# Attention inside a four-layer kernel: expert weights' preparation and the output projection in one block, softmax inverses spread by matmul, row mask in the maximum

**Profile.** How to read it: one execution, slowest core, us unless ns; L and a number is a source line. 1 busy time by engine, 2 the same in 40 slices (tenths; PEclk the granted TensorE clock), 3 DMA queues, 4 the chain that set the end, 5 groups by cost and what they waited for, 6 DMA issues and landing times. The chain is left out here.

```text
span 2574.1 us, 47582 instructions
## 1 busy us (share of the span) xinstructions
PE 2334.5 (91%) x12710; PEld 1773.7 (69%) x12712; DVE 1497.5 (58%) x3155; ACT 977.3 (38%) x2202; POOL 1094.5 (43%) x993
## 2 busy tenths in 40 slices
PE   7969998996756999999999779999989998999998
PEld 5855455443535989989989648888855664788886
DVE  6336556663566555555555457999256665655554
ACT  3114555453254444444444342222255553312221
POOL 3128888776002666666667501111166663000000
PEclk9978999998866999999999879999999999999999
DMA  5458999996355999999999834447499761000001
GB/s 178 122 175 311 346 338 329 341 326 252 116 204 145 245 283 281 258 265 273 271 263 221 149 129 148 168 163 232 141 217 225 166 151 38 13 25 25 25 9 66
DMA packets 263307, 491.18 MB, mean 191 GB/s; under 512 B 31889, under 2 KB 149137, under 8 KB 253458
## 3 DMA queue, kind: packets, MB, share of 16 engines
q1 hardware_dynamic: 197202, 272.17, 34.9%
q0 software_dynamic: 62976, 212.42, 29.4%
q10 hardware_dynamic: 3024, 5.29, 0.6%
HBM read 592.96 MB, written 198.79 MB: 308 GB/s over the span
## 5 line engine op out<-in xcount | busy, mean ns | idle before, releaser
L1431 PE MATMUL m_ps_u<-m_ring,m_xT_hi 128*128 x1280 | 370.4, 350 | 0.2 <-issue 0.2
L1399 POOL DMA_INDIRECT expert_sum<-x_res,token_of x160 | 257.1, 1607 | 182.9 <-DMA expert_sum<-x_res,token_of 66.3
L808 ACT ACTIVATE probs<-ps_c 128x512 f32<-128x512 f32 (+3 forms) x384 | 179.1, 491 | 208.7 <-PE ps_c L741 102.7
L1431 PEld LDWEIGHTS m_ps_u<-m_ring,m_xT_hi 128*128 128x128 f32 x1280 | 236.7, 190 | 1.2 <-issue 0.6
L1431 PE MATMUL m_ps_u<-m_ring,m_xT_lo 128*128 x640 | 216.9, 339 | 0.0
L1392 POOL DMA_INDIRECT m_xg<-x_rows,token_of x160 | 172.5, 1078 | 100.6 <-issue 92.3
L709 PE MATMUL ps_r<-k_st,q_st 96*128 96x512 f32 (+3 forms) x384 | 163.8, 433 | 53.4 <-DVE neg_max L838 22.4
L1878 PE MATMUL s_ps<-s_x_hi,s_w_hi 128*128 128x512 f32 x512 | 199.7, 390 | 1.6 <-POOL s_w_lo L1848 1.6
L1878 PE MATMUL s_ps<-s_x_lo,s_w_hi 128*128 128x512 f32 x512 | 199.3, 389 | 0.0
L1878 PE MATMUL s_ps<-s_x_hi,s_w_lo 128*128 128x512 f32 x512 | 199.2, 389 | 0.0
L2647 DVE TENSOR_TENSOR x_res<-f_ps_o,x_res 128x512 f32<-128x512 f32 x176 | 109.3, 684 | 143.4 <-PE f_ps_o L2540 143.4
(11 more groups left out here) (357 smaller groups left out, 5782.0 us busy)
## 6 DMA issues: line engine op xcount, KB each, us to landing
m_ring<-w_split SPq DMA_DIRECT2D x160, 1536.0 KB
m_ring<-w_split SPq DMA_DIRECT2D x160, 768.0 KB
w_split<-e_gu_parts POOLq DMA_DIRECT2D x32, 1536.0 KB
proj<-s_out SPq DMA_DIRECT2D x32, 1024.0 KB, 4.0
e_raw_gu<-w_experts POOLq DMA_DIRECT2D x32, 768.0 KB
w_split<-e_dn_parts POOLq DMA_DIRECT2D x32, 768.0 KB
e_raw_dn<-w_experts POOLq DMA_DIRECT2D x32, 512.0 KB
q_st<-q_parts SPq DMA_DIRECT2D x32, 256.0 KB
```

The costliest lines, as they stand in the source:

```text
L808: nc.scalar.activation(probs[a][j % RING][:, :width], ps_c[(j * BATCH + a) % BUFS][:, :width], ACT.Exp, scale=SCALE).then_inc(exp_done, 1)
L1399: pool.indirect_dma_start(acc[j % 2], rows_at(j), y[j % TURNS], None, bounds_check=PADDED - 1, oob_is_err=True, compute_op=ALU.add).then_i ...
L1431: last = nc.tensor.matmul(ps_u[b % 2][:, :W_UP], x[b % 2][:, k, :], ring[:, first + k * GU_ROW:][:, bass.ds(place, W_UP)], start=(n == 0), ...
```

**Old kernel.**

- median of 3 runs: 2577.18 us (2575.45 to 2577.74)
- profiled execution: 2575.64 us, span 2574.1 us
- TensorE busy: 2334.5 us (91%)
- VectorE, ScalarE, GpSimd busy: 1497.5, 977.3, 1094.5 us
- DMA: 491.18 MB, mean 191 GB/s
- heads (`attend`): about 180 to 625 us of the span
- output projection: about 631 to 700 us

**Computes.**

```python
q = jnp.einsum('btc,hcd->bhtd', x, Wq) + bq[None, :, None, :]      # k and v likewise
scores = jnp.einsum('bhtd,bhsd->bhts', q, k) * scale
causal = jnp.triu(jnp.full((Tn, Tn), neg, dtype=scores.dtype), k=1)
probs = jax.nn.softmax(scores + causal, axis=-1)
y = jnp.einsum('bhts,bhsd->bhtd', probs, v)
y = y.transpose(0, 2, 1, 3).reshape(Bn, Tn, H * D)
return y @ Wo + bo
```

**Modification.** One block now holds `attend` and `output_projection`, so that GpSimd may still be splitting experts' weights while the projection runs. ScalarE copies the values, not GpSimd. GpSimd splits `wo` in two halves, after the first two heads and before the last two. The loops over heads of the other engines are written out. Queries have three buffers, and the DRAM layout of queries and keys makes each half one contiguous row; outputs are stored by halves. Diagonal row scores are masked by VectorE: one instruction adds the mask and reduces. The inverses are spread by a matmul with a 0/1 matrix, straight into PSUM, where VectorE multiplies them with `y`; steps of the projection have rings of three buffers.

```diff
 def attention(...)
-    qk = {n: nc.dram_tensor(f"{n}_parts", (HEADS, 2, DH, N_TOK), F32).ap() for n in "qk"}
+    qk = {n: nc.dram_tensor(f"{n}_parts", (HEADS, 2, DH, 2, BATCH, GROUP), F32).ap() for n in "qk"}
...
+        block = ctx.enter_context(nc.Block())
...
 def attend(...), GpSimd
-            def take_v(it, e):
-                u = unit(it, e)
-                if not (isinstance(it, int) and it == 0):
-                    pool.wait_ge(pv_done, (u - 1) * PER_UNIT + BATCH * RING)
-                    pool.sem_inc(turns_begun, 1)
-                nc.gpsimd.tensor_copy(v_pair[e][:, :, :DH], v_rows[:, :, bass.ds(u * DH, DH)]).then_inc(v_ready, 1)
...
+            def split_wo(half):
+                ks = slice(half * KD // 2, (half + 1) * KD // 2)
+                pool.wait_ge(wo_loaded, half * 16 + 16)
...
+                nc.gpsimd.tensor_copy(wo_hi[:, ks, :], raw_wo[:, :, :]).then_inc(wo_split, 1)
...
             body(0, False)
+            split_wo(0)
             with pool.Fori(1, BODIES - 1) as it:
                 body(it, False)
+            split_wo(1)
             body(BODIES - 1, True)
-            pool.wait_ge(wo_loaded, 16)
...
 SyncE
+            for u in range(HEADS):
...
+                if u + E < HEADS:
+                    sp.wait_ge(cols_done, u * PER_UNIT + 8 * BATCH)
+                    load_k(u + E, 0)
+                store_y(u, 0)
+                if u + E < HEADS:
+                    sp.wait_ge(cols_done, (u + 1) * PER_UNIT)
+                    load_k(u + E, 1)
+                store_y(u, 1)
+                if u + Q_BUFS < HEADS:
+                    for half in range(2):
+                        load_q(u + Q_BUFS, half)
...
 TensorE, rows
-                if diagonal:
-                    last = nc.tensor.matmul(ps[:, w - P:w], ident_bf[:, :], mask[:, :], start=False, stop=True)
...
 ScalarE
+            def take_v(u):
+                if u >= E:
+                    act.wait_ge(pv_done, (u - 1) * PER_UNIT + BATCH * RING)
+                nc.scalar.copy(v_pair[u % E][:, :, :DH], v_rows[:, :, u * DH:(u + 1) * DH]).then_inc(v_ready, 1)
...
+                        if j == 5 and E <= unit(it, e) + 1 < HEADS:
+                            take_v(unit(it, e) + 1)
...
 VectorE
-                nc.vector.tensor_reduce(dst, ps_r[n % BUFS][:, :w], AX.X, ALU.max, negate=True).then_inc(max_done, 1)
+                if c + w == (tb + 1) * P:
+                    nc.vector.tensor_tensor_reduce(ps_r[n % BUFS][:, :w], ps_r[n % BUFS][:, :w], mask[:, HALF - w:], -1.0, -NEG, ALU.add, ALU.min, dst).then_inc(max_done, 1)
+                else:
+                    nc.vector.tensor_reduce(dst, ps_r[n % BUFS][:, :w], AX.X, ALU.max, negate=True).then_inc(max_done, 1)
...
-                if half == 0:
-                    dve.wait_ge(y_stored, (u + 1) * 64)
+                dve.wait_ge(y_stored[half], (u + 1) * 64)
...
 def output_projection(...), TensorE
+            def spread_inverse(n):
...
+                nc.tensor.matmul(ps_n[n % BUFS][:, :], of_head[:, k * P:(k + 1) * P], of_chunk[g % 2][:, :, :].rearrange("p c t -> p (c t)"),
+                                 start=True, stop=True).then_inc(spread, 1)
...
+            pe.wait_ge(wo_split, 4)
+            for n in range(len(STEPS)):
+                pe.wait_ge(lo_done, n + 1)
                 for s in range(SUB):
+                    project_tile(n, s)
+                if n + BUFS < len(STEPS):
+                    spread_inverse(n + BUFS)
...
 ScalarE
+            def take_chunks(g):
...
+                for c in range(PER_GROUP):
+                    nc.scalar.activation(of_chunk[g % 2][:, c, :], sums[:, :], ACT.Copy, scale=in_chunk[:, g * PER_GROUP + c:g * PER_GROUP + c + 1]).then_inc(chunk_taken, 1)
...
 VectorE, divide
-                nc.vector.tensor_tensor(y[g % 2][:, k, :], y[g % 2][:, k, :], inv[g % 2][:, k, :], ALU.mult).then_inc(y_ready, 1)
+                dve.wait_ge(spread, n + 1)
+                nc.vector.tensor_tensor(ps_n[n % BUFS][:, :], y[n % Y_BUFS][:, :], ps_n[n % BUFS][:, :], ALU.mult).then_inc(y_ready, 1)
```

More of the change, by code:

```diff
@@ L234, in attention @@
         norm_and_project(nc, x_in, x_res, x_loaded, ident, w, b_qk, b_v, bo, qk, v_rows)
[L235 to L238, removed]
+        sb = lambda n, s, dt=F32: ctx.enter_context(nc.sbuf_tensor(n, s, dt))
+        wo_hi, wo_lo = sb("wo_hi", [P, KD, D], F32R), sb("wo_lo", [P, KD, D], F32R)
+        raw = [sb(f"e_raw_gu{x}", [P, W_GU]) for x in range(2)], [sb(f"e_raw_dn{x}", [P, W_RAW - W_GU]) for x in range(2)]
+        parts = [sb(f"e_gu_parts{x}", [P, 2 * W_GU], F32R) for x in range(2)], sb("e_dn_parts", [P, 3 * D], F32R)
+        in_chunk, in_head, of_head = sb("o_in_chunk", [P, P // HEADS]), sb("o_in_head", [P, HEADS]), sb("o_of_head", [P, D])
+        sem = semaphores(ctx, nc)
+        block = ctx.enter_context(nc.Block())
+        wo_split = sem("wo_split")
+        attend(nc, block, sem, qk, v_rows, yT, all_sums, w_raw, w_split, raw, parts, wo, wo_hi, wo_lo, wo_split)
+        output_projection(nc, block, sem, x_res, ident, yT, all_sums, wo_hi, wo_lo, wo_split, in_chunk, in_head, of_head)
 def norm_and_project(nc, x_in, x_res, x_loaded, ident, w, b_qk, b_v, bo, qk, v_rows):
@@ L488, in _, with attend @@
                     add_v(n // V_EVERY)
-def attend(nc, qk, v_rows, yT, all_sums, w_raw, w_split, wo, wo_hi, wo_lo):
+def attend(nc, block, sem, qk, v_rows, yT, all_sums, w_raw, w_split, raw, parts_of, wo, wo_hi, wo_lo, wo_split):
     E = 2
@@ L505, in attend @@
     RING = 4
+    Q_BUFS = 3
     BUFS = 3
@@ L537, in attend @@
         gu_split, dn_split = sem("e_gu_split"), sem("e_dn_split")
-        wo_loaded, wo_split = sem("wo_loaded"), sem("wo_split")
-        block = ctx.enter_context(nc.Block())
+        wo_loaded = sem("wo_loaded")
         unit = lambda it, e: it * E + e
@@ L646, in _, with load_q @@
         def _(sp):
-            part = lambda n, u, i, j, half: qk[n][bass.ds(u, 1), i:j, :, :].rearrange("h a d (b t) -> (h a d) b t", b=BATCH)[:, :, half * HALF:(half + 1) * HALF]
-            def load_q(it, e, half, loaded):
+            part = lambda n, u, i, j, half: qk[n][bass.ds(u, 1), i:j, :, half].rearrange("h a d b t -> (h a d) (b t)")
+            def load_q(u, half):
+                loaded = (q_low_loaded, q_up_loaded)[half][u % Q_BUFS]
                 for row, i, j in ((0, 0, 2), (2, 0, 1)):
-                    sp.dma_start(q_st[e][row * DH:(row + j - i) * DH, :, half * HALF:(half + 1) * HALF].bitcast(F32), part("q", unit(it, e), i, j, half)).then_inc(loaded, 16)
@@ L653, in load_k @@
-            def load_k(it, e, half, loaded):
+                    sp.dma_start(q_st[u % Q_BUFS][row * DH:(row + j - i) * DH, half, :, :].rearrange("p b t -> p (b t)").bitcast(F32), part("q", u, i, j, half)).then_inc(loaded, 16)
+            def load_k(u, half):
+                loaded = (k_low_loaded, k_up_loaded)[half][u % E]
                 for row, i, j in ((0, 0, 1), (1, 0, 2)):
-                    sp.dma_start(k_st[e][row * DH:(row + j - i) * DH, :, half * HALF:(half + 1) * HALF].bitcast(F32), part("k", unit(it, e), i, j, half)).then_inc(loaded, 16)
@@ L670, in body @@
[L670 to L692, removed]
+                    sp.dma_start(k_st[u % E][row * DH:(row + j - i) * DH, half, :, :].rearrange("p b t -> p (b t)").bitcast(F32), part("k", u, i, j, half)).then_inc(loaded, 16)
@@ new lines, in load_wo, with store_y @@
+            def load_wo(half):
+                sp.dma_start(raw_wo[:, :, :], wo[half * D // 2:(half + 1) * D // 2, :].rearrange("(k p) d -> p k d", p=P)).then_inc(wo_loaded, 16)
+            def store_y(u, half):
+                sp.wait_ge(y_done, u * 2 + half + 2)
+                cols = slice(half * HALF, (half + 1) * HALF)
+                for a in range(BATCH):
+                    toks = slice(a * T + half * HALF, a * T + (half + 1) * HALF)
+                    sp.dma_start(yT[u:u + 1, :, toks].rearrange("h d t -> (h d) t"), y_st[a * COL:a * COL + DH, cols]).then_inc(y_stored[half], 16)
+                    sp.dma_start(all_sums[u:u + 1, toks], y_st[a * COL + DH:a * COL + DH + 1, cols]).then_inc(y_stored[half], 16)
@@ new lines, in _ @@
+            for half in range(2):
+                sp.sem_inc(y_stored[half], 64)
+            for half in range(2):
+                load_q(0, half)
+                load_k(0, half)
+            for half in range(2):
+                load_q(1, half)
+                load_k(1, half)
+            for half in range(2):
+                load_q(2, half)
+            load_wo(0)
+            for u in range(HEADS):
+                if u == 1:
+                    sp.wait_ge(wo_split, 2)
+                    load_wo(1)
+                if u + E < HEADS:
[7 more added lines that the diff above has]
+                if u + Q_BUFS < HEADS:
+                    for half in range(2):
+                        load_q(u + Q_BUFS, half)
@@ L694, in _ @@
+            for half in range(2):
```

(181 more changed lines are left out.)

65 lines of the change are left out of this document (25 added, 40 removed).

**Forecast.** The prediction took GpSimd to bound the heads, TensorE close behind. Heads some 50 us sooner plus the projection 7 us closer made 57 us, of which it took 55 for DMA load: 2522 us, range 2503 to 2554.

**Effect.** New time over old: 0.9732, so faster.

The changed kernel takes 2506.74 us (median of 4 runs, 2504.72 to 2515.43) against 2577.46 us: ratio 0.9732, 95% interval 0.9707 to 0.9757. The span of the profiled execution fell from 2574.1 to 2503.8 us, by 70.3 us.

The account below looks back on a forecast made before the run.

Parts of the forecast that it names:

- GpSimd's copies tie both engines together and bind the kernel before: Heads: GpSimd, copying values only between two pairs of experts, paces the kernel before at 27.35 us a head, tying TensorE too.
- A head will take about 24 us, the heads end 50 us sooner: Heads: with the tie cut, masks off TensorE and most waits removed, they end near 574 us instead of 624.
- The masks: Heads: taking the row masks from TensorE removes 56.4 us of busy time in 241 products, counted as 30 to 40.
- The waits: Before the row scores: a third query buffer and stores by halves remove most of 30.5 us of waits.
- The projection comes 7 us closer behind the heads, and its products gain nothing: Behind the heads: TensorE's idle 22.61 us falls to about 15; products gain nothing; projection ends near 643 us, not 700.
- GpSimd's end is just under the projection's: Expert weights: GpSimd ends near 619 us, its last stores near 630, just under the projection's end near 643.
- The masked maximum might take twice as long: Strongest opposing case: VectorE then paces heads at 29 us or more, time about 2590 us; chance of slower overall 0.06.

**Why the prediction was right, and where its steps missed.**

**The main cause.** The kernel became 70.7 us faster because the heads take 382.4 us instead of 450.8, and because the output projection may now run while GpSimd still splits experts' weights. Neither is enough by itself. With the projection held until GpSimd's last store, and the heads left short, the kernel took 2565.21 us, 0.9971 of the time before. With the projection left free, and the heads made long again (449.3 us) by letting GpSimd copy the values, it took 2570.42 us (0.9999). GpSimd's own work takes until 624 us in either kernel (it turned from the weights to `wo` at 621.99 us before, and issues the last store of weights at 624.16 us after), and the end of the first block used to put the projection behind it.

**What made the heads short.** Several parts together; two of them take the whole gain away when they are put back, three others 20 to 30 us of it. With the outputs stored once a head and waited for as a whole, as before, the kernel took 2569.84 us (0.9983 of the time before). With GpSimd copying the values again it lost all as well. With the old small operations on the maxima back it took 2528.91 us, with the row masks back on TensorE 2526.74 us, with two buffers for queries 2536.29 us (2512.49 to 2546.57). The losses sum to far more than the gain, as stores and copies each by themselves hold a head at about 27 us. The loops written out, the new DRAM layout of queries and keys, and the inverses spread by matmul were not tried alone.

**"GpSimd's copies tie both engines together and bind the kernel before": the tie was there, but the copies were not its way.** I inferred it from two equal paces, 27.35 us for GpSimd's copies and about the same for a head. No wait of TensorE for the copied values stands in the trace before: each copy ended 10.0 to 18.4 us ahead of the first product that reads it. And with only the whole stores back, ScalarE still copying the values, the heads took 442.2 us, nearly the 450.8 of before. Still the equal paces were no chance, as the heads kept step with GpSimd. In four heads in a row VectorE's cast of the maxima started 2.1 us into GpSimd's long subtraction and lasted until it ended, here two of them from the timeline before:

```profile
475.17 3.46 POOL L591 TENSOR_TENSOR e_gu_parts<-e_raw_gu,e_gu_parts 128x1536 fp32r<-128x1536 f32 x1 [0.18 <-POOL e_gu_parts L588]
477.27 1.38 DVE L850 CAST max_cols<-neg_max 128x8 fp32r<-128x8 f32 x1
...
502.55 3.45 POOL L591 TENSOR_TENSOR e_gu_parts<-e_raw_gu,e_gu_parts 128x1536 fp32r<-128x1536 f32 x1 [0.18 <-POOL e_gu_parts L588]
504.65 1.38 DVE L850 CAST max_cols<-neg_max 128x8 fp32r<-128x8 f32 x1
```

The copy of a head's first outputs, which has to wait for the stores of the head before, started 7.3 to 8.3 us after GpSimd began with an expert, in eleven heads in a row. With only the whole stores back it was 3.4 to 5.4 us, again in eleven heads in a row; in the changed kernel, where it waits for no store, it was anything from 0.6 to 12.7 us. GpSimd doesn't follow the heads: in the changed kernel, with heads of 21.6 us, it still takes 25.4 to 27.9 us for two experts where it splits no part of `wo`. So the heads followed GpSimd, through the landing of the stores and through small operations of VectorE. That the stores land late because the weights' transfers fill the DMA engines (share 0.95 before) is likely but not shown; no run changed those transfers. The copies of the values were one more tie behind these: with them back on GpSimd, TensorE waited 45.7 us for them.

**"A head will take about 24 us, the heads end 50 us sooner": right in direction, too small.** It took 21.6 us and the heads shrank by 68.4. Three terms were mis-sized:
- The masks, 30 to 40 us forecast, are worth 21.0 us of the heads (403.4 us with the masks back on TensorE, 382.4 without): 82 ns for a product that shows 234 ns of busy time.
- The waits, "most of 30.5 us", were worth more. With two query buffers and whole stores the heads took 64.2 us longer. TensorE waited 42.3 us for maxima and queries, which from 196 us on it doesn't in the changed kernel, and in the stretch from 340 to 420 us the granted clock was 0.94 instead of 1.00: what waited also ran slower. The stores are the larger part: whole stores alone cost the heads 59.8 us, two query buffers alone 15.5.
- The rewritten operations on the maxima were not in the sum at all. They are worth 30.2 us of the heads (412.6 us with the old ones back). In the trace before one sees why, in the tile view of `max_cols`:

```profile
L850 DVE CAST max_cols<-neg_max x32: 174/176/2807, 187.2 to 606.3; 128x8 fp32r<-128x8 f32 x32
L852 DVE TENSOR_TENSOR max_cols<-neg_max,max_cols x32: 174/177/3384, 187.4 to 606.5; 128x8 fp32r<-128x8 f32 x32
```

The medians are 176 and 177 ns, but some last 2807 and 3384 ns for eight elements a partition. Of the 80 small operations on the maxima in that trace, 35 last over 300 ns, and every one of the 35 ends 21 to 47 ns after an instruction of GpSimd; with the old operations back in the changed kernel it is 22 of 79, ending 24 to 42 ns after one. As reductions, in the changed kernel, they never last over 174 ns. The Trainium skill's page SBUF — State Buffer, section Who interferes with whom, says that casts, and `tensor_tensor` with both inputs in SBUF, can be shut out by GpSimd on a pair of ports that only one engine holds at a time, while `tensor_reduce` on trn2 never is; by that rule these two operations suffer and the reductions don't, and the trace agrees.

One new wait took 11.7 us back: SyncE stood for GpSimd's first half of `wo` with the keys of a head queued behind it. That is read from the trace; another order of the loads was not tried.

**"The projection comes 7 us closer behind the heads, and its products gain nothing": missed.** From the last copy out of PSUM to the next layer it takes 80.9 us, 76.6 before. The first product still comes 21.0 us after that copy starts, as GpSimd turned to the second half of `wo` only at 572.48 us, in front of its last pair of experts; with heads that end at 555 us that is too late, and TensorE waited 5.21 us. From the first product to the start of the last it takes 57.6 us instead of 52.0, as the spreading products, 1.02 us for a pair of instructions in the timeline, stand among them. An earlier splitting of `wo` was not tried.

**"GpSimd's end is just under the projection's": held.** Its last store is issued at 624.16 us, 5 us later than forecast; the projection's last sums start at 634.1 us. The two misses, 68.4 us instead of 50 and 4.3 more instead of 7 less, worked against each other: 57 us were forecast up to the next layer, 64.9 came. Had the projection come 7 us closer as forecast, the time would have been near 2495 us instead of 2506.74, outside 2503 to 2554: that it lies inside is in part luck.

**"The masked maximum might take twice as long": it doesn't.** For 512 columns it takes 698 ns and 142 ns for reading its sum out, where the plain reduction took 684.

**What to carry to other kernels.**

When two engines keep the same pace, look for the wait that ties them before calling one the limit. If no wait names the tie, look where in one engine's cycle the other's instructions start: if the distance is the same again and again, as in the heads before, the two are tied through something that they share, and there can be several such ties, all of which a change has to cut. Undo each part by itself: parts that are all necessary each seem worth the whole gain, so such losses must not be added. Work on a third engine that runs on past a stage is only hidden if no end of a block, no buffer and no small copy makes the stage wait for it.

**What the runs showed of the hardware.**

- Small VectorE operations are not small beside a busy GpSimd: casts and two-input operations on 128x8 elements averaged 384 to 1125 ns with the old operations back, reductions on the same data 157 to 172 ns. All that lasted over 300 ns ended 21 to 47 ns after an instruction of GpSimd, 35 in the kernel before and 22 with the old operations back.
- A store is part of the compute loop if its buffer is single and waited for as a whole: with two query buffers and whole stores back, VectorE waited 13 times, up to 7.6 us, for outputs to land, with the DMA engines 92% busy from 340 to 420 us, and TensorE's row scores waited 24.5 us for its maxima.
- TensorE's granted clock was lower where it waited: 0.94 from 340 to 420 us with 67.60 of 80 us busy (two query buffers and whole stores back), 1.00 with 79.69 in the changed kernel.
